# Last stage: the second inverse transform signalled and awaited by PSUM bank

## The diff under test

The second transform runs its matmuls bank by bank: for each bank it waits until the product of the half before has been taken from that bank, does the four matmuls of the bank, and signals. VectorE waits for each bank instead of each half, so `idftw_mm` counts 8 for an image instead of 2. The starting value of the counting semaphores becomes 4, so that no wait has a value below 1.

```diff
-START = 1
+START = 4
@@ TensorE
                 for half in range(2):
                     pe.wait_ge(idfth_copy, START + 2 * b + half + 1)
-                    if half == 0:
-                        pe.wait_ge(out_mul, START + 8 * b)
-                    else:
-                        pe.wait_ge(out_mul, START + 8 * b + 4)
-                    for c in range(16 * half, 16 * half + 16):
-                        rows, at = slice(2 * C * (c % 2), 2 * C * (c % 2) + 2 * C), W * (c % 16 // 4)
-                        m = pe.matmul(ps[:, 4 + c % 4, at:at + W], u[rows, c // 2, :], idftw[rows, :], start=True, stop=True)
-                    m.then_inc(idftw_mm, 1)
+                    for q in range(4):
+                        pe.wait_ge(out_mul, START + 8 * b + 4 * half + q - 3)
+                        for c in range(16 * half + q, 16 * half + 16, 4):
+                            rows, at = slice(2 * C * (c % 2), 2 * C * (c % 2) + 2 * C), W * (c % 16 // 4)
+                            m = pe.matmul(ps[:, 4 + q, at:at + W], u[rows, c // 2, :], idftw[rows, :], start=True, stop=True)
+                        m.then_inc(idftw_mm, 1)
@@ ScalarE
-                    act.wait_ge(idftw_mm, START + 2 * b)
+                    act.wait_ge(idftw_mm, START + 8 * b)
@@ VectorE
                 for half in range(2):
-                    dve.wait_ge(idftw_mm, START + 2 * b + half + 1)
                     for q in range(4):
+                        dve.wait_ge(idftw_mm, START + 8 * b + 4 * half + q + 1)
```

## The computation

```python
c_ft = rfft2(c)                                   # c = gn(x)
out_ft[:, :, :16, :16]  = einsum('bixy,ioxy->boxy', c_ft[:, :, :16, :16],  w1)
out_ft[:, :, -16:, :16] = einsum('bixy,ioxy->boxy', c_ft[:, :, -16:, :16], w2)
g = irfft2(out_ft, s=(128, 128))
l = conv3x3(c, wrap) + bias
x = x + g * l
```

## Baseline

| | |
|---|---|
| time, median of 3 runs | 2391.45 us (2381.02 to 2391.6) |
| profiled execution: its time, its span | 2396.21 us, 2394.4 us |
| first inverse transform along H of the stage starts | 2219.50 us |
| first multiplication of images 0 and 3 | 2230.01 us, 2287.75 us |
| last addition of image 7 ends | about 2385.2 us |
| granted clock, share of busy DMA, 2250 to 2270 us | 0.58, 1.00 (220 GB/s) |
| the same, 2290 to 2310 us | 0.50, 1.17 (272 GB/s) |
| the same, 2330 to 2350 us | 0.50, 1.14 (297 GB/s) |

### One profiled run, no edit

The page is one execution under the profiler, slowest core; times in us unless marked ns, Lnnn a source line. Parts: engine busy times, 40 slices in busy tenths (PEclk is TensorE's granted clock), DMA queues, the critical chain, the costliest instruction groups (busy, mean ns, idle before and its releaser), DMA issues.

```text
span 2394.4 us, 85342 instructions
## 1 busy us (share of the span) xinstructions
PE 1968.2 (82%) x38916; PEld 1390.3 (58%) x38916; DVE 1210.4 (51%) x2300; ACT 1137.6 (48%) x1986; POOL 185.8 (8%) x131
## 2 busy tenths in 40 slices
PE   4777599999996989988998999985468888877765
PEld 2344344444444777777777877764465666545654
DVE  3455334444446555555555555541567666722444
ACT  0111336666655555555555555542457766641210
POOL 1000000000010000000000000001333333200000
PEclk9998799999998999999999999997669999976555
DMA  6765844669453444443444344445445452495897
GB/s 136 185 167 124 166 92 101 172 171 230 150 156 114 68 70 81 68 80 67 78 69 78 65 80 71 73 75 172 107 133 155 144 164 85 108 206 167 169 294 221
DMA packets 610284, 306.13 MB, mean 128 GB/s; under 512 B 418236, under 2 KB 586054, under 8 KB 602566
## 3 DMA queue, kind: packets, MB, share of 16 engines
q1 hardware_dynamic: 599376, 283.93, 51.5%
q10 hardware_dynamic: 10560, 16.93, 2.9%
HBM read 172.28 MB, written 128.54 MB: 126 GB/s over the span
## 4 chain that ended last, share of the span: by engine, by line
PE 65%; DVE 9%; ACT 7%; SPq 7%; DMA 7%; issue 5%; ACTq 0%; POOL 0%; DVEq 0%
PE ps L685 12%; PE ps L644 12%; PE ps L764 11%; PE ps L692 7%; PE ps L723 7%; PE ps L748 6%; SPq L455 5%; ACT arena L956 4%; DMA arena<-xcl 4%; PE ps L803 3%; DVE arena L1496 2%; ACT arena L1044 2%; PE ps L918 2%; DMA arena<-x_dram 1%; DVE arena L1418 1%
## 5 line engine op out<-in xcount | busy, mean ns | idle before, releaser
L1418 DVE TENSOR_TENSOR arena<-arena 128x1024 f32<-128x1024 f32 (+1 forms) x308 | 350.7, 1160 | 240.3 <-ACT arena L1036 239.5
L748 PE MATMUL ps<-arena 62*64 62x108 f32 x11008 | 338.6, 257 | 91.8 <-DMA arena<-xcl 59.2
L1036 ACT ACTIVATE arena<-ps 128x1024 f32<-128x1024 f32 (+1 forms) x308 | 297.3, 982 | 150.7 <-PE ps L723 150.4
L748 PEld LDWEIGHTS ps<-arena 62*64 62x64 f32 x11008 | 291.5, 134 | 131.6 <-issue 37.2
L723 PE MATMUL ps<-arena 63*64 63x128 f32 (+1 forms) x9504 | 326.4, 271 | 28.9 <-issue 14.9
L1044 ACT COPY arena<-ps 128x864 f32<-128x864 f32 x258 | 222.4, 880 | 265.7 <-PE ps L764 241.5
L956 ACT ACTIVATE arena<-arena,nmr,rstd 128x128 f32<-128x128 f32 x752 | 295.2, 512 | 31.5 <-DVE nmr L1232 31.5
L723 PEld LDWEIGHTS ps<-arena 63*64 63x64 f32 x9504 | 280.4, 135 | 36.1 <-issue 20.6
L685 PE MATMUL ps<-arena 128*128 128x512 f32 x640 | 289.1, 597 | 14.6 <-ACT arena L970 14.6
L764 PE MATMUL ps<-arena 64*64 64x384 f32 (+1 forms) x3168 | 264.7, 482 | 1.2 <-issue 1.2
L685 PEld LDWEIGHTS ps<-arena 128*128 128x128 f32 x640 | 120.8, 190 | 167.9 <-issue 167.9
(11 more groups left out here) (135 smaller groups left out, 1806.1 us busy)
## 6 DMA issues: line engine op xcount, KB each, us to landing
arena<-xcl SPq DMA_DIRECT2D x688, 60.0 KB, 2.7
x_dram<-arena SPq DMA_DIRECT2D x16, 2048.0 KB, 7.1
arena<-x_dram SPq DMA_DIRECT2D x16, 2048.0 KB, 15.1
arena<-l_dram SPq DMA_DIRECT2D x32, 1024.0 KB, 13.5
xcl<-arena SPq DMA_DIRECT2D x8, 3072.0 KB, 10.9
arena<-in_x SPq DMA_DIRECT2D x32, 512.0 KB, 10.5
y_dram<-arena ACTq DMA_DIRECT2D x64, 256.0 KB, 5.7
arena<-in_x SPq DMA_DIRECT2D x16, 1024.0 KB, 16.4
```

Of the source, the lines that this page charges most:

```text
L748: mm = pe.matmul(ps[T2 * j:T2 * j + T2, bank + t, STEPS * uu:STEPS * uu + STEPS], xs[T2 * t:T2 * t + C + LANES, e, j, u, :], own[T2 * t:T2 ...
L1036: nc.scalar.activation(own, raw_op, ACT.Tanh).then_inc(fill_tanh, 1)
L1418: nc.vector.tensor_tensor(own, own, d, ALU.add).then_inc(op_done, 1)
```

## Forecast, written ahead of the run

Bounds: TensorE and VectorE taking turns for images 0 to 2, then the `x` load with DMA saturated. Gains of 7 us at the lower clock and near 20 us at a lifted one, weighed to 11 us, gave 2380 us, range 2365 to 2397.

## Measured

New time over old: 0.9951, so close to no change.

The changed kernel takes 2377.16 us (median of 13 runs, 2367.82 to 2386.7) against 2388.72 us before (13 runs, 2378.14 to 2397.82). The ratio is 0.9951, 95% interval 0.9934 to 0.9969: 11.6 us or half a per cent faster. The profiled spans are 2377.6 and 2394.4 us.

The account below looks back on a forecast made before the run.

Parts of the forecast that it names:

- two cases: Last stage: 7 us gain at the lower clock, near 20 us if continuous TensorE work lifts it; weighed to 11 us.
- The 4 us: Gain from the first images: TensorE needs 18.9 us an image, about the old period, but VectorE ends some 4 us sooner.
- The removed wait: Images 0 to 2: VectorE's 3.16 us wait for the second half goes, and VectorE can start after one bank.
- The price of the order: Second transform: four consecutive matmuls share 64 partitions and overlap only across bank boundaries, about 5.9 us a half instead of 3.79.
- The faster clock: Images 0 to 2: at VectorE's 10.6 us if the clock lifts, loads 11 to 16 us sooner, gain near 20 us.
- The later images: Images 4 to 7: each two-image load chain loses 3.16 us of compute, at most 6 us, less what saturated DMA takes back.
- The way to slower: No matmuls overlap, clock stays low: 7.2 us a half, 21.5 us an image, TensorE-bound, about 2400 us; slower had chance 0.09.

## Looking back

### Why the prediction was right in time, and where its reasons held

**The main cause.** TensorE and VectorE no longer take turns, half by half, over the same four PSUM banks. That brought the stage 7.74 us forward by the time image 3 could start, and 6.5 us more after image 6 had started. In between, 0.49 us was lost: there the DMA engines move 6.3 MB an image and were already full (share 1.14, about 300 GB/s). The stage went from 174.9 to 161.15 us, the kernel from 2388.72 to 2377.16 us. Neither the new order nor a faster clock is the cause: the order alone made the kernel slower (ratio 1.0067), and signals for pairs of banks, under which the clock stayed at or near its lower level in the first images (0.50 to 0.59), gave the same ratio (0.9953) as the change (0.9951).

**The total: right, and partly by luck.** The forecast was 2380 us, 11 us of gain. That was a weighting of two cases: 7 us at the lower clock (4 from the first images, 3 from the later ones) and near 20 us if the clock rose. The clock rose in the first images, and the gain was 11.6 us. The parts also differ: the first images gave 7.74 us and the later ones 6.0 us (6.5 - 0.49). The 4 us came from holding an image to 18.9 us, near the old 19.3, so that the gain came only once. With pairs of banks an image took 15.9 us without the faster clock, and the gain added up: the first store came 4.6 us sooner into the stage, the second 8.0 us, and image 3 8.1 us.

**The removed wait: right.** The forecast had VectorE finishing an image some 4 us sooner; the first store is issued 19.9 us into the stage instead of 24.5. With the new matmul order, but the old waits for a half, the stage took 185.16 us. Letting TensorE alone wait by bank brought 172.14 us, since VectorE still waited 6.58 us for the next image's whole half. Letting VectorE also start on the first bank brought 161.15 us. VectorE's early start without TensorE's early refill was not run.

**The price of the order: right in kind, and 0.8 us a half too high.** The forecast had 5.9 us a half instead of 3.79, since four consecutive matmuls then read the same 64 partitions; measured without waits it was 5.13 us. The forecast's term was 13 calls of 0.45 us, a price taken from full-array matmuls of 512 columns; 13 calls in 5.13 us are 0.39 us each. Whether the price or the count was off, no run tells. By itself the new order makes the kernel slower, ratio 1.0067 [1.0043, 1.0091]. In the changed kernel it is hidden, within the intervals: with waits for pairs of banks, channels alternating again and a half back at 3.79 us, the ratio was 0.9953, the same as 0.9951. The Trainium skill, "TensorE: Matmul & The Clock Gate", section "Part 3: Packing small matmuls — row/col tiling", says that matmuls in different row groups run at the same time while matmuls keep program order. The traces agree, with 0.24 us a call alternating and 0.32 us in the new order. The consecutive matmuls share their bank as well as their partitions, and no run takes these two apart.

**The faster clock: it came, and most of the gain promised for it did not.** The forecast said that if continuous work lifted the clock, images 0 to 2 would run at VectorE's 10.6 us, loads would start 11 to 16 us sooner, and the gain would be near 20 us. TensorE did work without a gap from the stage's first matmul to 2252 us, the granted clock was 0.83 from 2230 to 2250 us, the transform along H fell from 7.05 to 3.70 us, and the first two images took 10.75 and 11.2 us. The step that failed is the one from there to the loads. Image 2 was through 21.3 us sooner into the stage (41.8 us instead of 63.1), yet image 3's `x` load was issued only 7.9 us sooner (45.3 us instead of 53.2). It stands in the queue behind the second store and two `l` loads. SyncE came to that store 13.2 us sooner (30.6 us instead of 43.8), but with the DMA engines full (share 1.19 from 2250 to 2270 us, 1.00 before) the store took 3.6 us to issue instead of 0.4 and the two loads 11.0 us instead of 8.9. VectorE then waited 18.7 us. With pairs of banks the transform along H of images 0 to 2 stayed at 7.05 us, those images took 15.9 us, and image 3 started 60.2 us into the stage, against 60.5. So going from 15.9 to 11 us an image was worth nothing. At the lower clock the changed order would take 17.3 us an image, an estimate from its rows (7.05 + 2 x 5.13), and the second store would come 1.4 us later than with pairs; no run shows this case, so the clock may have been worth a microsecond or two.

**The later images: the bound was right, the place was not.** The forecast allowed at most 6 us over images 4 to 7, less what the saturated DMA takes back. From image 3's start to image 6's nothing was gained. Image 7, behind the last load, gave 3.44 us between its start and image 6's, and 3.06 us of removed wait within itself. That the limit in the middle is bytes and not the order of SyncE's queue was shown from two sides. Issuing the `x` load ahead of the `l` loads started image 3 9.7 us sooner, but the stage ended only 1.3 us sooner, and the ratio, 0.9963, agrees with that of the change. Leaving out the `l` loads of images 3 to 7 brought the changed stage to 120.03 us and the old one to 155.15, a gap of 35.1 us instead of 13.75. These loads carry issue time as well as bytes, but the rate speaks for the bytes: images 3 to 6 took 21.6 us each with 6.3 MB (291 GB/s) and 13.6 us each with 4.2 MB (308 GB/s). The Trainium skill, "DMA: Bandwidth & Descriptors", section "Issuing engines are not separate DMA queues", says that transfers share the 16 engines whoever issues them. No run here issued these loads from another engine.

**The way to slower** that the forecast named needed matmuls that never overlap, 7.2 us a half, with TensorE setting the pace to the end. At 5.13 us a half TensorE did not set it: it sat idle for 15 us from image 3's first half to its second, which waits for VectorE, and VectorE for the load.

### What to carry to other kernels

A signal for each buffer can pay where two engines take turns over the same buffers; give it to both sides. Here the producer refilling early took 13.0 us off the stage and the consumer starting early, added to it, another 11.0 us. Before pricing it, find the stage's next limit: here time gained ahead of a saturated stretch of DMA counted only as far as it started the transfers sooner, and time gained behind the last load counted in full. A finer handshake may force another order of matmuls; price that apart, and try a granularity that keeps the overlap.

### What was not expected of the hardware

- The granted clock did not follow TensorE's busy share. In the changed kernel TensorE was busy for 10.00 of 10 us in both of these stretches, at a granted clock of 0.83 in the first, behind work without a gap, and of 0.50 in the second, soon after it had been idle for 15.1 us. The work is not the same in both, and what sets them apart is open.

```profile
2230.00:2240.00 10.00, 10.00 (x187) 9.68 (x187) 9.65 (x16) 3.07 (x5) 0.00 (x0) 0.83 0.88 163
2280.00:2290.00 10.00, 10.00 (x142) 9.16 (x144) 7.42 (x12) 1.07 (x2) 0.00 (x0) 0.50 1.23 227
```

- In the kernel before without the `l` loads, images 2 to 7 began 17.0 us apart instead of 19.3, since the transform along H of those images took 4.0 to 4.2 us instead of 7.05. TensorE's work is the same as before; only the traffic and its timing differ. Why the clock rose there is open.
- In the changed kernel two `l` loads take SyncE 9.0 us to issue early in the stage and up to 16.1 us when the DMA engines are full (share 1.07 to 1.23 in stretches of 10 us). So an issue time in the chain of waits may be the transfers' own limit, seen from the queue.
